# Root of the node degrees on GpSimd: one instruction ahead of the weight splits, or sixteen spread over the middle stage

## Chip, core and metric

One core of one Trainium2 chip runs the whole program in a single launch. The metric is the device time of that launch in microseconds (us), as the median of several runs. The engines are named as the profile names them: PE (TensorE, matmul), PEld (its weight loads), DVE (VectorE), ACT (ScalarE), POOL (GpSimd) and SP (SyncE, which here only issues transfers); POOLq and SPq are the queues of transfers that POOL and SP issue.

## What is computed

Two blocks, each a graph convolution and a mixture of experts, are applied to 128 graphs of 64 nodes with 128 channels (8192 rows):

```python
x = x + gnn0(layernorm(x), adj)
x = x + ffn0(layernorm(x))        # attention, then 8 experts, the best 2 of each row
x = x + gnn1(layernorm(x), adj)
x = x + ffn1(layernorm(x))        # 6 experts, the best 2 of each row

def gnn1(x, adj, weight, bias):
    d_inv_sqrt = (jnp.sum(adj, axis=-1) + 1e-05) ** (-0.5)
    adj_norm = d_inv_sqrt[..., :, None] * adj * d_inv_sqrt[..., None, :]
    support = jnp.einsum('bni,io->bno', x, weight)
    return jnp.einsum('bnm,bmo->bno', adj_norm, support) + bias
```

The change concerns only `d_inv_sqrt`, one number for each of the 8192 nodes.

## The kernel before

The program has three stages. Every stage treats rows in tiles of 128 (one row on each of the 128 partitions).

**First stage** (to about 325 us): layer norm, the first graph convolution, attention and the router of the 8 experts, over 16 groups of 4 tiles. It also sums the adjacency rows: `deg_all` is a 128x64 array, four columns a group, and holds the sum plus 1e-5. Each row is scattered into two slots in device memory (`slots_in`), by indirect transfers that POOL issues.

**Middle stage** (about 330 to 608 us): the 8 experts over 71 blocks of 256 slots. In iteration k PE transposes block k (L2207), does 18 matmuls for the hidden layer of block k-1 (L2195) and 12 for the output of block k-2 (L2232). DVE splits the weights in a high and a low part (`w_lo`, L1769), multiplies (`prod`, L1775 and L1778), and copies a finished block from PSUM into one of two buffers `ys` (L1752). That copy counts up the semaphore `y_copied`, and SP then stores `ys` into `slots_out`. Each `ys` buffer is used by every second block, so a copy waits until the store two blocks earlier has landed. The first 16 and the last iterations are written out, those between run in a loop; between the blocks DVE does small jobs for the stages around (L1790 to L1815 among them).

**Last stage** (from about 608 us, with a first part laid ahead into the last blocks): the second graph convolution and the six experts, over the same 16 groups. DVE reads `deg_all` there in `scale` (L1873, L1874), from 571.2 us on.

POOL runs its program in order and has three duties here. `last_group` issues the last scatters. `weights` loads the last stage's small weights (17 transfers, counted by `ld_w`), takes the root of `deg_all`, and splits three weights in a high part (L1494) and a low part (L1497). Then `sweep` goes through the last stage, and its function `gt` issues the gathers (L1517): eight indirect transfers a group that fetch rows of `slots_out`, each 128 rows of 512 bytes. Groups 0 and 1 gather during the middle stage, and their gathers wait on `y_copied`:

```python
pool.wait_ge(y_copied, 20 + n if g == 0 else 40 + n if n < 4 else LOOPED - 4 + n)
```

Here n counts the eight gathers of group g, and LOOPED is 60. LEAD, which the change uses, is 16; NG is 16 groups and TG 4 tiles. DVE needs group 0's rows in iteration 60 (`add0`, L1834). ACT, DVE and PE each wait once for `prepared` to be 8: DVE in iteration 60, PE and ACT at the start of the last stage's work.

## Time and profile before

| what | us |
|---|---|
| median of 3 runs | 952.45 |
| the runs | 951.75 to 954.82 |
| the profiled execution, its own time | 948.17 |
| its span, first to last instruction | 946.3 |
| mean granted TensorE clock in it, share of full speed | 0.965 |

The profile is of one execution. Its span is 1.9 us shorter than its own time, which is what lies around the first and last instruction. A timeline row gives the start, the duration, the engine, the line, the operation, and in brackets how long the engine had been idle and what it had waited for. The chain of waits follows the end of the program back from each piece of work to what released it.

### The profile page before, as it was taken

What the parts mean: (1) busy time and instruction counts of PE and PEld (TensorE: products, weight loads), DVE (VectorE), ACT (ScalarE), POOL (GpSimd) and SP (SyncE); (2) the same over time, 40 slices, a digit from 0 to 9 for tenths busy, and PEclk for the clock granted to TensorE, in tenths of its full rate; (3) what the DMA queues carried; (4) which work ended last, traced back from release to release, by engine and by line L of the source; (5) the groups of instructions that cost most, each with busy time, mean ns of one, the idle gap of its engine ahead of it and who ended that gap; (6) DMA issues with size and microseconds to landing.
All of it is one profiled execution on the core that took longest, in us unless ns stands there. A gap on an engine that the chain in (4) does not pass through costs nothing.

```text
span 946.3 us, 23508 instructions
## 1 busy us (share of the span) xinstructions
PE 860.0 (91%) x6650; PEld 684.7 (72%) x6651; DVE 728.5 (77%) x2864; ACT 552.4 (58%) x1167; POOL 431.3 (46%) x428
## 2 busy tenths in 40 slices
PE   5799889889886499999999999889999999999998
PEld 4688778778765389999999999755555555555553
DVE  4588788888764469877777788778888888888863
ACT  3488777767853255566565665355555555555554
POOL 3137767667655595013011002275666665566410
PEclk9999999999986599999999999999999999999999
DMA  5311211211200186666666665133444333344322
GB/s 170 100 36 52 69 45 50 61 47 47 95 32 29 33 241 179 164 176 180 167 171 170 172 173 146 38 108 107 130 157 127 110 111 109 106 137 146 118 78 90
DMA packets 102413, 105.94 MB, mean 112 GB/s; under 512 B 27102, under 2 KB 86384, under 8 KB 100176
## 3 DMA queue, kind: packets, MB, share of 16 engines
q1 hardware_dynamic: 91808, 86.36, 31.5%
q0 software_dynamic: 8880, 18.19, 6.2%
q10 hardware_dynamic: 1664, 0.66, 0.3%
q8 instruction: 28, 0.46, 0.2%
q14 instruction: 33, 0.27, 0.1%
HBM read 79.94 MB, written 25.23 MB: 111 GB/s over the span
## 4 chain that ended last, share of the span: by engine, by line
PE 32%; issue 15%; POOL 12%; DVE 4%; ACT 1%; DMA 1%; ACTq 0%; POOLq 0%; DVEq 0%; SPq 0%
PE banks L2195 15%; PE banks L2232 9%; POOL expert_rows L1517 9%; PE banks L2356 2%; PE banks L2207 2%; POOL rs_c L1535 1%; PE banks L2324 1%; PE banks L2348 1%; POOL xb_c L1527 1%; DMA slots_out<-ys 1%; PE banks L2264 1%; PE banks L2253 1%; DVE base_all L1891 0%; ACT h L1601 0%; DVE st_d L1899 0%
## 5 line engine op out<-in xcount | busy, mean ns | idle before, releaser
L1517 POOL DMA_INDIRECT expert_rows<-slots_out,slot_c x128 | 146.4, 1144 | 89.6 <-DVE ys L1752 58.4
L368 POOL DMA_INDIRECT slots_in<-flat,slot_now x120 | 120.3, 1003 | 39.1 <-issue 39.1
L2195 PE MATMUL banks<-xT_hi,w_hi 128*128 128x256 f32 (+1 forms) x426 | 125.7, 295 | 0.6 <-DVE w_lo L1769 0.4
L2195 PE MATMUL banks<-xT_hi,w_lo 128*128 128x256 f32 (+1 forms) x426 | 119.7, 281 | 0.0
L2195 PE MATMUL banks<-xT_lo,w_hi 128*128 128x256 f32 (+1 forms) x426 | 119.3, 280 | 0.0
L2232 PE MATMUL banks<-w_sb,prod 128*128 (+1 forms) x852 | 106.8, 274 | 3.2 <-DVE ys L1752 3.0
L2232 PEld LDWEIGHTS banks<-w_sb,prod 128*128 128x128 f32 (+1 forms) x852 | 101.0, 191 | 3.9 <-issue 3.8
L2195 PEld LDWEIGHTS banks<-xT_hi,w_hi 128*128 128x128 f32 (+1 forms) x426 | 75.1, 176 | 1.1 <-issue 1.1
L2195 PEld LDWEIGHTS banks<-xT_lo,w_hi 128*128 128x128 f32 (+1 forms) x426 | 75.4, 177 | 0.0
L2195 PEld LDWEIGHTS banks<-xT_hi,w_lo 128*128 128x128 f32 (+1 forms) x426 | 75.2, 177 | 0.0
L2324 PE MATMUL banks<-f_hi,ew_hi 128*128 128x512 f32 x96 | 65.5, 683 | 8.1 <-ACT h L1601 7.9
L1575 ACT ACTIVATE w_hi<-w_raw 128x684 fp32r<-128x684 f32 x71 | 54.9, 773 | 29.5 <-PE banks L2195 24.2
L1584 ACT ACTIVATE xT_hi<-banks,ln 128x256 fp32r<-128x256 f32 x71 | 33.7, 474 | 57.8 <-PE banks L2207 56.5
L1542 POOL TENSOR_TENSOR rs_d<-var_d,mhalf 128x4 f32<-128x4 f32 x16 | 17.9, 1119 | 99.8 <-DVE var_d L1915 99.5
L1769 DVE TENSOR_TENSOR w_lo<-w_raw,w_hi 128x684 fp32r<-128x684 f32 x71 | 61.3, 864 | 0.0
L1535 POOL TENSOR_TENSOR rs_c<-var_c,mhalf 128x4 f32<-128x4 f32 x16 | 20.7, 1292 | 83.3 <-DVE var_c L1867 81.8
L1608 ACT ACTIVATE flat<-banks,eb 128x512 f32<-128x512 f32 x64 | 43.8, 686 | 23.8 <-DVE ys L1943 14.2
L1752 DVE COPY ys<-banks 128x256 f32<-128x256 f32 x71 | 30.0, 422 | 34.0 <-PE banks L2232 31.5
L1590 ACT ACTIVATE act<-banks 128x512 f32<-128x512 f32 x71 | 42.6, 600 | 19.5 <-PE banks L2195 19.3
L1778 DVE TENSOR_TENSOR prod<-banks,act 128x512 f32<-128x512 f32 x71 | 48.9, 688 | 0.0
L1766 DVE SCALAR_TENSOR_TENSOR xT_lo<-banks,ln,xT_hi 128x256 fp32r<-128x256 f32 x71 | 34.2, 481 | 18.1 <-ACT xT_hi L1584 18.0
L349 POOL TENSOR_TENSOR rs_b<-var_b,mhalf 128x8 f32<-128x8 f32 x16 | 28.9, 1808 | 30.4 <-DVE var_b L607 30.1
(310 smaller groups left out, 2414.7 us busy)
## 6 DMA issues: line engine op xcount, KB each, us to landing
gate_bc<-gates_dram SPq DMA_DIRECT2D x16, 1536.0 KB
w_raw<-in_w SPq DMA_DIRECT2D x71, 342.0 KB
xs<-slots_in SPq DMA_DIRECT2D x71, 128.0 KB
slots_out<-ys SPq DMA_DIRECT2D x71, 128.0 KB
base_all<-in_x SPq DMA_DIRECT2D x16, 256.0 KB
out<-ob SPq DMA_DIRECT2D x16, 256.0 KB
slots_in<-zrow SPq DMA_DIRECT2D x20, 128.0 KB
adjt<-in_adj_t SPq DMA_DIRECT2D x32, 64.0 KB
```

The lines of the kernel that those rows point to most:

```text
L368: G.indirect_dma_start(out=slots_in, out_offset=bass.IndirectOffsetOnAxis(ap=slot_now0[p][:, n:n + 1], axis=0), in_=flat[p][:, n // 2, :], ...
L1517: G.indirect_dma_start(out=rows[p][:, n, :], out_offset=None, in_=slots_out[0:filled(g) * R, :], in_offset=bass.IndirectOffsetOnAxis(ap=sl ...
L1575: S.activation(w_hi[:, u % 2, :], w_raw[:, u, :], ACT.Copy).then_inc(w_hi_done, 1)
L1584: S.activation(xT_hi[:, u % 2, :], banks[0][:, 0:R], ACT.Copy, scale=ln[:, 1:2]).then_inc(hi_done, 1)
L1590: S.activation(act1[:, par, 0:2, :].rearrange("p c r -> p (c r)"), banks[1 + 3 * par][:, :], ACT.Silu).then_inc(silu_done, 1)
L1608: S.activation(h2[n % 3][:, :], banks[B_B[n]][:, :], ACT.Relu, bias=eb2[:, n:n + 1]).then_inc(per["rb"].sem, 1)
L1766: V.scalar_tensor_tensor(xT_lo[:, u % 2, :], banks[0][:, 0:R], ln[:, 1:2], xT_hi[:, u % 2, :].bitcast(f32), ALU.mult, ALU.subtract).then_i ...
L1769: V.tensor_tensor(w_lo[:, u % 2, :], w_raw[:, u, :], w_hi[:, u % 2, :].bitcast(f32), ALU.subtract).then_inc(w_lo_done, 1)
L1778: V.tensor_tensor(prod[:, par, 0:2, :].rearrange("p c r -> p (c r)"), banks[3 + 3 * par][:, :], act1[:, par, 0:2, :].rearrange("p c r -> p ...
L2195: last = T.matmul(banks[bank][0:m, half * R:(half + 1) * R], ww[:, par, n * HIDP + c * P:n * HIDP + c * P + m], xx[:, par, :], start=q == ...
L2232: last = T.matmul(banks[7][:, t * P:(t + 1) * P], prod[0:widths[c], par, c, t * P:(t + 1) * P], w2_sb[0:widths[c], bass.ds(e * (KC * C) + ...
L2324: last = T.matmul(banks[B_A[n]][:, :], ww[:, w], ff[p][:, :], start=q == 0, stop=q == 2)
```

## The change

The single root over all 64 columns (L1491) goes away. In its place, behind the last of the weight splits, stand 16 instructions of four columns each. Part n first waits until 16 + 2n blocks of the middle stage have been copied (`y_copied`), so one part goes with every second block, the last at the 46th copy. The counts on `prepared` shift by one, and the final one is still 8.

```diff
-                        G.tensor_tensor(deg_all[:, :], deg_all[:, :], mhalf[:, :], ALU.pow).then_inc(prepared, 1)
                         pool.wait_ge(ld_w, 16 * NW)
                         for high, w in ((ew1_hi, ew1), (rw1_hi, rw1), (eb3_hi, eb3)):
                             G.tensor_copy(high[:, :], w[:, :]).then_inc(prepared, 1)
-                        pool.wait_ge(prepared, 4)
+                        pool.wait_ge(prepared, 3)
                         for low, w, high in ((ew1_lo, ew1, ew1_hi), (rw1_lo, rw1, rw1_hi), (eb3_s, eb3, eb3_hi)):
                             G.tensor_tensor(low[:, :], w[:, :], high[:, :].bitcast(f32), ALU.subtract).then_inc(prepared, 1)
-                        pool.wait_ge(prepared, 7)
+                        pool.wait_ge(prepared, 6)
                         G.tensor_copy(eb3_s[0:16, :], eb3_hi[0:16, :].bitcast(f32)).then_inc(prepared, 1)
+                        for n in range(NG):
+                            part = slice(n * TG, (n + 1) * TG)
+                            pool.wait_ge(y_copied, LEAD + 2 * n)
+                            last = G.tensor_tensor(deg_all[:, part], deg_all[:, part], mhalf[:, part], ALU.pow)
+                        last.then_inc(prepared, 1)
                         pool.wait_ge(prepared, 8)
```

POOL's row of instructions at this place, before, from behind the last weight loads to the first gathers of the last stage (`eb`, `ew`, `rw` are the weights, `expert_rows` the gathered rows, `spare_c` a one-column instruction that only carries a wait; in brackets the semaphores waited for):

```order
L1491 TENSOR_TENSOR deg_all<-deg_all,mhalf 128x64
L1494 CAST ew_hi<-gate_bc 128x768 [waits ld_w1]
L1494 CAST rw_hi<-rw 128x128
L1494 CAST eb_hi<-eb 24x128
L1497 TENSOR_TENSOR ew_lo<-gate_bc,ew_hi 128x768 [waits prepared]
L1497 TENSOR_TENSOR rw_lo<-rw,rw_hi 128x128
L1497 TENSOR_TENSOR eb_s<-eb,eb_hi 24x128
L1499 CAST eb_s<-eb_hi 16x128 [waits prepared]
L1514 TENSOR_TENSOR spare_c<-mhalf 128x1 [waits st_slots1,pick,st_slots0,prepared]
L1517 DMA expert_rows<-slots_out,slot_c 128x128 [waits y_copied] x8
L1514 TENSOR_TENSOR spare_c<-mhalf 128x1 [waits pick,held,st_slots1,st_slots0]
L1517 DMA expert_rows<-slots_out,slot_c 128x128 [waits y_copied] x4
```

The same place on POOL with the change (its lines are numbered differently behind L1491):

```order
L1493 CAST ew_hi<-gate_bc 128x768 [waits ld_w1]
L1493 CAST rw_hi<-rw 128x128
L1493 CAST eb_hi<-eb 24x128
L1496 TENSOR_TENSOR ew_lo<-gate_bc,ew_hi 128x768 [waits prepared]
L1496 TENSOR_TENSOR rw_lo<-rw,rw_hi 128x128
L1496 TENSOR_TENSOR eb_s<-eb,eb_hi 24x128
L1498 CAST eb_s<-eb_hi 16x128 [waits prepared]
L1502 TENSOR_TENSOR deg_all<-deg_all,mhalf 128x4 [waits y_copied] x16
L1518 TENSOR_TENSOR spare_c<-mhalf 128x1 [waits st_slots1,pick,st_slots0,prepared]
L1521 DMA expert_rows<-slots_out,slot_c 128x128 [waits y_copied] x8
L1518 TENSOR_TENSOR spare_c<-mhalf 128x1 [waits pick,held,st_slots1,st_slots0]
L1521 DMA expert_rows<-slots_out,slot_c 128x128 [waits y_copied] x4
```

Two things moved: the weight splits now stand directly behind the loads, and sixteen waits on `y_copied` stand ahead of all twelve gathers that belong to the middle stage. The rows of the other engines are the same in both programs.

## Rows read from the trace of the kernel before

**Rows 1.** The page's first part: busy time, share of span, instructions.

```profile
PE 860.0 (91%) x6650; PEld 684.7 (72%) x6651; DVE 728.5 (77%) x2864; ACT 552.4 (58%) x1167; POOL 431.3 (46%) x428
```

**Rows 2.** Stretches: length; busy PE, PEld, DVE, ACT, POOL; clock; DMA share; GB/s.

```profile
350.00:360.00 10.00, 9.06 (x79) 8.86 (x78) 7.59 (x18) 5.40 (x11) 9.98 (x5) 1.00 0.86 265
...
420.00:430.00 10.00, 10.00 (x89) 10.00 (x88) 7.28 (x14) 5.91 (x11) 3.44 (x3) 1.00 0.71 193
...
510.00:520.00 10.00, 10.00 (x90) 10.00 (x88) 7.40 (x14) 6.10 (x11) 0.00 (x0) 1.00 0.62 159
```

**Rows 3.** Chain of waits, middle stage, in order of time: start, us, what.

```profile
346.90 7.99 DMA slots_out<-ys
...
364.85 2.13 PE banks L2195 x18
...
368.92 2.13 PE banks L2195 x18
372.61 2.13 PE banks L2195 x18
...
512.83 2.13 PE banks L2195 x18
516.52 2.13 PE banks L2195 x18
```

**Rows 4.** Timeline of POOL in the middle stage: start, duration, operation, idle before.

```profile
348.95 2.64 POOL L1490 DMA_DIRECT2D eb<-in_e_b  x5
351.61 10.60 POOL L1491 TENSOR_TENSOR deg_all<-deg_all,mhalf 128x64 f32<-128x64 f32 x1
362.17 0.82 POOL L1494 CAST ew_hi<-gate_bc 128x768 fp32r<-128x768 f32 x1
...
364.18 1.83 POOL L1497 TENSOR_TENSOR ew_lo<-gate_bc,ew_hi 128x768 fp32r<-128x768 f32 x1
...
408.13 0.20 POOL L1514 TENSOR_TENSOR spare_c<-mhalf 128x1 f32<-128x1 f32 x1 [40.93 <-DMA slots_out<-ys]
418.03 1.73 POOL L1517 DMA_INDIRECT expert_rows<-slots_out,slot_c  x1 [9.71 <-DVE ys L1752]
```

**Rows 5.** Timeline of DVE while POOL takes the root and splits weights.

```profile
358.80 0.86 DVE L1769 TENSOR_TENSOR w_lo<-w_raw,w_hi 128x684 fp32r<-128x684 f32 x1
...
361.99 0.41 DVE L1752 COPY ys<-banks 128x256 f32<-128x256 f32 x1
...
362.72 1.00 DVE L1769 TENSOR_TENSOR w_lo<-w_raw,w_hi 128x684 fp32r<-128x684 f32 x1
...
364.57 1.53 DVE L1793 CAST gate_bc<-slots_f 128x128 int32<-128x128 f32 x1
...
366.44 0.41 DVE L1752 COPY ys<-banks 128x256 f32<-128x256 f32 x1
...
372.44 0.21 DVE L1800 CAST gate_bc<-gate_bc 128x128 f32<-128x128 int32 x1
```

**Rows 6.** Timeline of DVE at the 16th and 46th copy and at iterations 60 and 63.

```profile
401.95 0.42 DVE L1752 COPY ys<-banks 128x256 f32<-128x256 f32 x1 [0.58 <-PE banks L2232]
...
512.76 0.42 DVE L1752 COPY ys<-banks 128x256 f32<-128x256 f32 x1 [0.68 <-PE banks L2232]
...
513.95 0.86 DVE L1769 TENSOR_TENSOR w_lo<-w_raw,w_hi 128x684 fp32r<-128x684 f32 x1
...
559.96 1.13 DVE L1834 SCALAR_TENSOR_TENSOR x2a<-expert_rows,gate_c,base_all 128x128 f32<-128x128 f32 x4
...
572.55 0.15 DVE L1874 TENSOR_TENSOR xscale<-rs_c,deg_all 128x4 f32<-128x4 f32 x1
```

**Rows 7.** POOL's groups by form: other roots of 128x4, with their means (ns).

```profile
L1535 POOL TENSOR_TENSOR rs_c<-var_c,mhalf 128x4 f32<-128x4 f32 x16 | 20.7, 1292 | 83.3 <-DVE var_c L1867 81.8 <-issue 1.4
...
L340 POOL TENSOR_TENSOR rs_a<-var_a,mhalf 128x4 f32<-128x4 f32 x16 | 16.5, 1030 | 33.7 <-DVE var_a L561 33.7
```

**Rows 8.** Transfers by issue: count, KB each, median us to landing.

```profile
eb<-in_e_b POOLq DMA_DIRECT2D x5, 3.0 KB, 5.8
```

## The prediction

> **What bounds the kernel now.** I read the page's busy times first, then a table of stretches through the middle stage, then the chain of waits, and last the timelines of POOL and DVE around the instruction that moves. The busy times [rows 1] show PE at 91% of the span and POOL at 46%, but an average says little: the change touches only the middle stage, so that stage must be read by itself. There, in the stretches of 10 us [rows 2], the reader is to see PE busy for 10.00 of 10.00 us at the full granted clock in 420 to 430 and in 510 to 520, and DVE at about 7.3. The chain of waits [rows 3] runs there through PE's 18 hidden matmuls of each block, one set every 3.69 us (372.61 - 368.92, and again 516.52 - 512.83). PE sets the pace, and anything on POOL or DVE counts only where it makes PE wait. The trace has two such places near the moved work. In the first, the chain goes through a store of `ys` of 7.99 us that began at 346.90 [rows 3], while the transfers' share was 0.86 [rows 2]; this is the loads' doing, and the change leaves the loads where they are. In the second, the step from 364.85 to 368.92 is 4.07 us instead of 3.69 [rows 3]: PE lost 0.38 us there.
>
> **Where the 0.38 us come from.** POOL is in its weight splits then: `ew_lo` runs from 364.18 to 366.01 [rows 4]. DVE started a small cast of 128x128 at 364.57 which took 1.53 us and so ended with POOL's subtraction, at 366.10; a cast of the same shape later took 0.21 us [rows 5]. DVE was thus held for about 1.3 us, its copy of `ys` slipped to 366.44 and ended at 366.85 [rows 5], and PE, which had finished its hidden matmuls at 364.85 + 2.13 = 366.98 and may not overwrite that bank any earlier than the copy allows, restarted late. The single root itself did no such thing: during its 10.60 us [rows 4] DVE's weight split at 358.80 took 0.86 us [rows 5], the same as at 513.95 when POOL is idle [rows 6].
>
> By the Trainium skill, "SBUF — State Buffer", section "SBUF: two separate sides", GpSimd and VectorE share one pair of ports as an exclusive lock, held for the whole instruction, against VectorE instructions in a two-port mode and against those with two SBUF inputs. The held cast agrees with that. The weight split, which has two SBUF inputs, doesn't: by the rule it would have had to wait until 362.2, and it ran at its usual 0.86 us inside the root. I go by the rows, and keep the rule for the second rival.
>
> **Part 1: the long root leaves 351.61 to 362.21.** It is 10.60 us of POOL time that nobody waits for: the readers of `deg_all` come at about 572 us [rows 6], and POOL was idle for 40.93 us behind the splits [rows 4]. By itself this is worth nothing. What it does is let the splits start earlier. Their loads bound this: the last were issued by 351.6 and land after a median of 5.8 us [rows 8], so at about 357; the splits then run from 357 to about 362 instead of 362.2 to 367.2. `ew_lo` comes 2.0 us behind the first cast (364.18 - 362.17) and so at about 359.0 to 360.9. DVE's small cast of 364.57 then meets no POOL work, ends at about 364.8, and the copy of `ys` comes about 1.3 us earlier, ahead of PE's need. **Gain 0.38 us.** The bounds: if the loads landed only just before 362.2 nothing moves, and the gain is 0; above it I can only reach 0.38, as PE has no other lost time there that hangs on the splits.
>
> At their new place the splits meet other DVE work: a weight split at 358.80 and then the copy at 361.99, which ends at 362.40 [rows 5]. PE needs that copy at 364.85 - 3.69 + 2.13 = 363.29, so DVE may be late by 0.9 us there. Beside POOL's first cast the weight split at 362.72 took 1.00 instead of 0.86 us [rows 5]: 0.14 us, which 0.9 covers. I take no cost, with an upper end below (rival 2).
>
> **Part 2: sixteen roots of four columns.** The nearest rows are the other roots of 128x4 on POOL: 1030 ns each in the first stage, 1292 in the last [rows 7]. That makes 16 x 1.03 = 16.5 to 16 x 1.29 = 20.7 us of POOL time in place of 10.6. Each starts right behind a `ys` copy; the parts lie two periods or 7.4 us apart and POOL is idle between. None is on the path. For the last I check what DVE does beside it: the copy ends at 513.18, the part runs to about 514.2 or 514.5, and DVE's weight split stands at 513.95 to 514.81 [rows 6], for PE's use at 516.52 [rows 3]. There are 1.7 us of room, more than a whole part. Cost 0. The added waits are on POOL alone: DVE already counts `y_copied` up, so it pays nothing for them.
>
> **Part 3: what is queued behind the new waits.** POOL works in order, so the eight gathers of group 0 and four of group 1 now stand behind the 46th copy. Before, group 0's began at 418.03 [rows 4] and went out one a block. Now POOL comes free at about 514.4. A gather occupied it for 1.73 us [rows 4], so twelve take 12 x 1.73 = 21 us, to 535, and twice that, to 556, if the gaps between them are as long as the gathers. DVE first needs group 0's rows, the first eight, at 559.96 [rows 6]: they are issued by 528, or by 542 with such gaps, and at least 18 us are left for the last to land. Group 1's other four gathers wait for the 60th copy (512.8 + 14 x 3.69 = 564.5) as before. So the order of the last stage's beginning stays, and the cost is 0 on that side.
>
> The other side of the burst is the transfers. With a gather every 3.7 us the share rose from 0.62 to 0.71 [rows 2]. Gathers every 1.8 us or so would add about twice that, to some 0.8, for 21 us or a little more. What could be late then is a store of `ys`. The 16th copy ended at 402.37 [rows 6] and POOL saw its store land at 408.13 [rows 4], 5.8 us later; the same buffer is wanted 7.0 us after a copy ends (2 x 3.69 - 0.4). So 1.2 us are free before DVE waits, and some 1.8 more before PE does (a copy ends at 513.18, its bank is needed at 512.83 + 2.13 = 514.96) [rows 3, 6]. Three us on a store in a stream at 0.8 is unlikely: the store that did hold PE up took 7.99 us at 0.86. Cost 0, upper end in rival 3.
>
> **The sum.** The profiled execution's span of 946.3 us becomes 945.9, and with the 1.9 us around it its own time 948.17 becomes 947.8. That execution was 4.3 us under the median of the runs, which spread over 3.1 us; I carry the difference over: 952.45 - 0.38 = 952.1 us.
>
> **Rivals.** The bound for a visible difference is 0.3%, or 2.9 us, about what a measurement of this kernel can tell from no change.
>
> Rival 1, more is freed. The root would have slowed DVE in ways these rows don't show, and its going would also shorten what PE lost behind the store of 346.90, which was about 0.94 us: PE was busy for 9.06 of the 10 us of 350 to 360 [rows 2]. Against it: DVE was waiting for a transfer there, not for POOL, and the weight split kept its 0.86 us. Both losses together give 1.3 us: 951.1. To be visible it would need a gain of 2.9 us for which I find no stretch. Chance 6%, mostly for what I can't see.
>
> Rival 2, the stall is moved and not removed. `ew_lo` at 359.0 would hold DVE's weight split of 358.80, or whatever follows, for up to its 1.83 us; DVE would then be 1.83 - 0.9 = 0.9 us late for PE. Net 0.9 - 0.38 = +0.5: 953.0 us. For it speaks the held cast; against it that in the rows a weight split lost only 0.14 us to a cast. By the rule on the shared ports this is the case to expect. Chance 25%; it stays within the bound.
>
> Rival 3, slower: the burst of gathers makes stores of `ys` late. It decides from a store landing more than 3 us later than now, at 8.8 us behind its copy. Each late store would cost PE about the 0.94 us of the earlier case; the burst covers 21 us or some six blocks, so up to 6 x 0.94 = 5.6 us, and four late stores make 3.8 us: 955.9. For it: the room is small, and transfers of two queues meet. Against it: 0.8 is under the 0.86 that was needed for one such stall. Chance 6%.
>
> Rival 4, the change doesn't do what it says: the splits don't move because their loads land late. Then the time is 952.45. It is part of "same", with 8%.
>
> **How the numbers follow.** My forecast, a gain of 0.38 us, has 55%, the rivals 6, 25, 6 and 8. Forecast and rivals 2 and 4 are all within 0.3% (88%); rival 1 gives the 6% for faster and rival 3 the 6% for slower. The costs reach from 951.1 to 955.9, but most of the range is the measurement: the runs before lay between 951.75 and 954.82 and the profiled one at 948.17. I put 949.5 to 955.0 around 952.1.
>
> **What would show it.** Right: `ew_lo` at about 359 to 361; the step of PE near 366 at 3.69 us; sixteen roots of 1.0 to 1.3 us, each behind a copy, with DVE's weight splits still at 0.86 us; twelve gathers between 514 and about 540; PE at 10.00 of 10 us all through 510 to 540; `add0` near 559.6 without a wait for rows. Wrong: a gap on PE at 359 to 364, a wait of a `ys` copy for a store in 515 to 540, or a DVE wait for gathered rows at iteration 60.

## Result and profile after

The changed kernel takes 961.6 us in the median of 10 runs (957.94 to 966.24), the kernel before 951.16 beside it (10 runs, 945.49 to 954.82): 1.0119 times as long, with an interval of 1.009 to 1.0147. I had forecast 952.1, between 949.5 and 955.0. The change is slower by some 10 us, and the profiled execution took 961.7 us with a span of 959.9 against 946.3.

The page's busy times hardly differ from those of before [rows 1]: PE is busy for 866.5 instead of 860.0 us, and POOL's 15 more instructions add 1.2 us.

```profile
PE 866.5 (90%) x6650; PEld 690.3 (72%) x6651; DVE 727.1 (76%) x2864; ACT 552.0 (58%) x1167; POOL 432.5 (45%) x443
```

The table of stretches has the columns of [rows 2] and shows the place. The stretch 510 to 520 is as before; then PE, which was busy all through 520 to 540 in the kernel before, loses 2.18 and 2.57 us in two stretches and stands at a lower granted clock for part of them: 0.50, which is 1.2 GHz, in 527 to 529, right behind a stretch in which it was busy for 0.62 of 2 us. The kernel before has in 520 to 540:

```profile
520.00:530.00 10.00, 10.00 (x88) 10.00 (x87) 7.61 (x15) 6.11 (x12) 0.00 (x0) 1.00 0.63 176
530.00:540.00 10.00, 10.00 (x89) 10.00 (x88) 7.23 (x14) 6.11 (x11) 0.00 (x0) 1.00 0.64 170
```

The changed kernel:

```profile
510.00:520.00 10.00, 10.00 (x89) 10.00 (x89) 7.13 (x14) 5.82 (x11) 3.87 (x5) 1.00 0.65 173
520.00:530.00 10.00, 7.82 (x54) 7.62 (x53) 3.01 (x6) 1.63 (x3) 8.00 (x9) 0.83 0.48 131
530.00:540.00 10.00, 7.43 (x34) 6.08 (x33) 3.88 (x8) 3.63 (x8) 2.41 (x3) 0.66 0.42 113
...
525.00:527.00 2.00, 0.62 (x3) 0.63 (x4) 1.17 (x3) 0.47 (x1) 1.39 (x3) 0.85 0.14 40
527.00:529.00 2.00, 2.00 (x11) 2.00 (x11) 0.55 (x1) 0.00 (x0) 1.83 (x3) 0.50 0.42 124
...
535.00:537.00 2.00, 1.77 (x9) 1.48 (x8) 2.00 (x5) 2.00 (x5) 0.00 (x0) 0.50 0.22 66
537.00:539.00 2.00, 2.00 (x11) 2.00 (x11) 1.17 (x3) 0.13 (x1) 0.00 (x0) 0.50 0.42 38
```

The chain of waits (start, length, what) gives the size. Where [rows 3] had one set of hidden matmuls every 3.69 us, the set of 518.37 is followed by that of 539.67 in three blocks: 21.30 us instead of 3 x 3.69 = 11.07, a loss of 10.2 us. The chain itself names the cause only as something that it can't follow, three times within six microseconds.

```profile
516.81 1.34 PE banks L2236 x12
...
518.37 0.72 PE banks L2199 x6
...
519.72 2.32 another core or an unknown queue
...
522.89 0.61 another core or an unknown queue
...
523.66 2.02 another core or an unknown queue
...
526.38 2.92 PE banks L2236 x12
...
539.67 2.35 PE banks L2199 x18
```

The timeline of POOL (start, duration, operation, idle before) says what ran then. It holds the splits at the start of the stage, the last of the sixteen roots, and twelve gathers, one every 1.32 to 1.50 us, of which the last ends at 533.02.

```profile
350.26 2.64 POOL L1490 DMA_DIRECT2D eb<-in_e_b  x5
359.76 0.83 POOL L1493 CAST ew_hi<-gate_bc 128x768 fp32r<-128x768 f32 x1 [6.86 <-DMA eb<-in_e_b]
...
361.15 2.45 POOL L1496 TENSOR_TENSOR ew_lo<-gate_bc,ew_hi 128x768 fp32r<-128x768 f32 x1
...
515.11 1.01 POOL L1502 TENSOR_TENSOR deg_all<-deg_all,mhalf 128x4 f32<-128x4 f32 x1 [6.48 <-DVE ys L1756]
...
517.04 1.20 POOL L1521 DMA_INDIRECT expert_rows<-slots_out,slot_c  x1 [0.33 <-issue]
518.54 1.02 POOL L1521 DMA_INDIRECT expert_rows<-slots_out,slot_c  x1 [0.30 <-issue]
...
532.01 1.01 POOL L1521 DMA_INDIRECT expert_rows<-slots_out,slot_c  x1 [0.30 <-issue]
```

The timeline of ACT in the same 18 us shows who waited. Each of these instructions reads a result of PE; in the kernel before, none of ACT's waits of the middle stage carries the releaser "remote", which means that no event in the records explains the release. The second activation of 519.83 or so came at 522.06, and from then on they came later and later, until all was there at 534.3, 1.3 us after the last gather.

```profile
519.12 0.60 ACT L1594 ACTIVATE act<-banks 128x512 f32<-128x512 f32 x1 [0.23 <-PE banks L2199]
522.06 0.38 ACT L1596 ACTIVATE act<-banks 86x256 f32<-86x256 f32 x1 [2.34 <-remote]
...
530.03 0.60 ACT L1594 ACTIVATE act<-banks 128x512 f32<-128x512 f32 x1 [3.81 <-remote]
534.31 0.38 ACT L1596 ACTIVATE act<-banks 86x256 f32<-86x256 f32 x1 [3.68 <-remote]
```

PE's own timeline gives the other side. The activation of 534.31 reads matmuls of which the last began at 523.21, so by PE's row it came 10.8 us behind their end (523.49). And PE was held itself: in its set of 529.38 to 536.1 it stood still five times, 2.36 us in all, between matmuls among which the program has no wait ("issue" is time in which an engine waited for nothing that the profile shows).

```profile
523.21 0.28 PE L2199 MATMUL banks<-xT_hi,w_lo 128*86 128x256 f32 x1
...
531.45 0.34 PE L2199 MATMUL banks<-xT_hi,w_hi 128*86 128x256 f32 x1 [0.92 <-issue]
```

DVE has the same two kinds of wait: its product of 523.60 and the copy of `ys` at 525.71 were held back by a result of PE, while its product of 522.47 followed ACT's end (522.44) at once. The copy is what PE then waited for, 2.18 us, until 526.38. Signals from ACT to DVE and from DVE to PE were prompt; those that leave PE were late.

```profile
522.47 0.42 DVE L1779 TENSOR_TENSOR prod<-banks,act 86x256 f32<-86x256 f32 x1 [2.29 <-ACT act L1596]
523.60 0.69 DVE L1782 TENSOR_TENSOR prod<-banks,act 128x512 f32<-128x512 f32 x1 [0.71 <-remote]
525.71 0.42 DVE L1756 COPY ys<-banks 128x256 f32<-128x256 f32 x1 [1.41 <-remote]
```

So the account of the span's 13.6 us is: 1.31 stood there ahead of the moved work (the loads of `eb` were issued at 350.26 instead of 348.95), 0.54 more had come by the copy of the 46th block (514.61 against 512.76), 10.4 came between that copy and iteration 60, where DVE's `add0` starts at 572.25 against 559.96 (12.29 - 1.85), and the rest behind it.

### The profile page after: what moved, and what is told of

It is laid out like the page before. It is cut to its first block, busy times and chain, and to the rows that moved or that the text cites. A ratio compares the mean times of both kernels' runs of the same rounds, so it can differ in the third digit from the quotient of the medians.

```text
span 959.9 us, 23523 instructions
## 1 busy us (share of the span) xinstructions
PE 866.5 (90%) x6650; PEld 690.3 (72%) x6651; DVE 727.1 (76%) x2864; ACT 552.0 (58%) x1167; POOL 432.5 (45%) x443
## 4 chain that ended last, share of the span: by engine, by line
PE 32%; issue 15%; POOL 12%; DVE 4%; ACT 1%; DMA 1%; another core or an unknown queue 1%; POOLq 0%; DVEq 0%; SPq 0%; ACTq 0%
PE banks L2199 14%; PE banks L2236 9%; POOL expert_rows L1521 9%; PE banks L2360 2%; PE banks L2211 2%; POOL rs_c L1539 1%; PE banks L2328 1%; PE banks L2352 1%; POOL xb_c L1531 1%; DMA slots_out<-ys 1%; PE banks L2268 1%; PE banks L2247 1%; PE banks L2257 1%; DVE base_all L1895 0%
## 5 line engine op out<-in xcount | busy, mean ns | idle before, releaser
L1521 POOL DMA_INDIRECT expert_rows<-slots_out,slot_c x128 | 141.0, 1102 | 36.9 <-issue 34.7
L368 POOL DMA_INDIRECT slots_in<-flat,slot_now x120 | 120.4, 1004 | 39.1 <-issue 39.1
L2236 PE MATMUL banks<-w_sb,prod 128*128 (+1 forms) x852 | 110.8, 281 | 6.0 <-DVE ys L1756 6.0
L2236 PEld LDWEIGHTS banks<-w_sb,prod 128*128 128x128 f32 (+1 forms) x852 | 104.4, 196 | 7.2 <-issue 7.0
L1502 POOL TENSOR_TENSOR deg_all<-deg_all,mhalf 128x4 f32<-128x4 f32 x16 | 16.2, 1010 | 133.6 <-DVE ys L1756 133.6
```

Source lines behind the costliest of these rows:

```text
L368: G.indirect_dma_start(out=slots_in, out_offset=bass.IndirectOffsetOnAxis(ap=slot_now0[p][:, n:n + 1], axis=0), in_=flat[p][:, n // 2, :], ...
L1521: G.indirect_dma_start(out=rows[p][:, n, :], out_offset=None, in_=slots_out[0:filled(g) * R, :], in_offset=bass.IndirectOffsetOnAxis(ap=sl ...
L2236: last = T.matmul(banks[7][:, t * P:(t + 1) * P], prod[0:widths[c], par, c, t * P:(t + 1) * P], w2_sb[0:widths[c], bass.ds(e * (KC * C) + ...
```

## The experiments

My theory after this reading: the gathers, issued on GpSimd one behind the other, make PE's signals late. The rivals: the sixteen waits and roots do it, the splits at their new place, the traffic of the gathers beside the weight loads, or their scattered rows. All ratios are to runs of the kernel before beside them.

**The roots without the burst.** The changed kernel, with each gather at its old block between the roots (`roots` is called ahead of each gather with that gather's block).

```diff
-                        for n in range(NG):
-                            pool.wait_ge(y_copied, LEAD + 2 * n)
...
+                    def roots(upto):
...
+                        while rooted[0] < NG and LEAD + 2 * rooted[0] <= upto:
```

> The sixteen roots stay, each behind its own copy count, but the gathers stand between them and go out at their old times (copies 20 to 27 and 40 to 43, one a block); the weight splits stay directly behind the loads. Theory A (the burst of twelve gathers costs the time): the loss is gone, 0.995 to 1.004 of the time before, PE at 10.00 of 10 us from 400 to 560. Theory B (the roots, their waits or the moved splits cost it): still 1.008 to 1.015.

Measured: 951.24 us, 1.0005 (0.9984 to 1.0026), and PE is busy for 10.00 of each 10 us from 400 to 560. The roots, their waits and the splits cost nothing that can be measured. What is left is the burst.

**The burst without the roots.** The kernel before, its long root in place, but the twelve gathers all behind the 46th copy.

```diff
-                                pool.wait_ge(y_copied, 20 + n if g == 0 else 40 + n if n < 4 else LOOPED - 4 + n)
+                                pool.wait_ge(y_copied, 46 if g == 0 or n < 4 else LOOPED - 4 + n)
```

> The kernel before with its single long root in its old place, but the eight gathers of group 0 and the first four of group 1 wait for the 46th copy, so they go out back to back. Theory A: as slow as the changed kernel, 1.008 to 1.016 of the time before, with PE stopped in 515 to 540. Theory B: within 0.3% of the time before.

Measured: 957.33, 1.0066 (1.0026 to 1.0106). The stretches 520 to 540 are those of the changed kernel in kind, PE at 8.08 and 8.28 of 10:

```profile
520.00:530.00 10.00, 8.08 (x70) 7.87 (x69) 4.19 (x8) 3.38 (x6) 8.00 (x9) 1.00 0.65 180
530.00:540.00 10.00, 8.28 (x57) 7.89 (x58) 6.04 (x13) 4.69 (x10) 2.56 (x3) 0.83 0.43 110
```

The burst alone costs, though less than the 1.008 to 1.016 that I expected: 6 us here and 10 with the change. The stretches say where the difference lies. In 520 to 540 PE stands still for 3.6 us here (20 - 8.08 - 8.28) and for 4.8 in the changed kernel, and the granted clock lacks 1.7 us of full speed (10 x 0.17) against 5.1 (10 x 0.17 + 10 x 0.34). By this estimate most of it is the time at the lower clock. Why the clock stayed low longer there, no run says; the other kernels with such a burst lose 0.6 to 1.5%.

**The same, elsewhere and earlier.** The kernel before, with only group 0's eight gathers in a row, all behind the 28th copy.

```diff
-                                pool.wait_ge(y_copied, 20 + n if g == 0 else 40 + n if n < 4 else LOOPED - 4 + n)
+                                pool.wait_ge(y_copied, 28 if g == 0 else 40 + n if n < 4 else LOOPED - 4 + n)
```

> The kernel before with its single long root; only group 0's eight gathers are changed: all wait for the 28th copy and go out back to back, at about 447 us, instead of one a block from 418. If every burst of gathers holds PE up in proportion to its length past the third or fourth, wherever it stands: about half of the 6 to 10 us that twelve cost, 1.003 to 1.006 of the time before, with PE stopped between 447 and 460. If the place near the 46th copy mattered: 0.997 to 1.002.

Measured: 957.77, 1.0058 (1.0027 to 1.0089). The loss moves with the gathers, which ran from 448.85 to 459.8: PE has 7.21 of 10 us in 450 to 460, and the late signals stand there too. Eight gathers cost as much here as twelve in the run before, so the loss isn't in proportion to their number.

```profile
460.97 0.47 ACT L1584 ACTIVATE xT_hi<-banks,ln 128x256 fp32r<-128x256 f32 x1 [3.60 <-remote]
```

**The gathers spread.** The changed kernel, roots and all, with one gather a block from the 46th copy on.

```diff
-                                pool.wait_ge(y_copied, 20 + n if g == 0 else 40 + n if n < 4 else LOOPED - 4 + n)
+                                pool.wait_ge(y_copied, 46 + n if g == 0 else 54 + n if n < 4 else LOOPED - 4 + n)
```

> The changed kernel, but the twelve gathers behind the roots wait for the copies 46 to 57, one a block, instead of going out back to back. Theory A, if it is their cadence: 0.996 to 1.004 of the time before. If late gathers cost time because the rows come too late or because of where in the stage they stand: 1.005 or more. Theory B: 1.008 to 1.015.

Measured: 950.18, 0.999 (0.9967 to 1.0013), with PE at 10.00 of 10 us from 510 to 550. All of the loss is gone with the order of everything else kept.

**Only the distance changed.** The changed kernel, with one spare root of 1 us ahead of each gather of the burst; the gathers still follow one another without a wait.

```diff
+                                if g == 0 or n < 4:
+                                    for m in range(1):
+                                        G.tensor_tensor(gap[:, g * 16 + n * 2 + m, :], mhalf[:, 0:TG], mhalf[:, 0:TG], ALU.pow)
```

> The changed kernel with one more root of 128x4 on a spare tile (about 1.0 us of GpSimd time, no data of use) ahead of each of the twelve gathers: one gather every 2.35 us or so instead of every 1.32, twelve in about 28 us. If PE is held up only while gathers come faster than something drains them: the loss of 10 us is gone or down to 3 us at most, 0.997 to 1.004 of the time before. If it is the number of gathers without a pause of a block: still 1.006 to 1.012.

Measured: 950.05, 1.0018 (0.999 to 1.0046) against 947.26 beside it. The timeline of POOL shows the distance at 2.35 instead of 1.32 us, and PE's stretch beside it has no gap:

```profile
518.00 1.09 POOL L1525 DMA_INDIRECT expert_rows<-slots_out,slot_c  x1 [0.19 <-issue]
519.12 1.05 POOL L1524 TENSOR_TENSOR gap<-mhalf 128x4 f32<-128x4 f32 x1
520.35 1.08 POOL L1525 DMA_INDIRECT expert_rows<-slots_out,slot_c  x1 [0.19 <-issue]
```

GpSimd is busier here than in the changed kernel (9.13 of 10 us in 520 to 530), so it isn't GpSimd's being busy that counts, but the indirect transfers behind one another.

**Four in a row.** The changed kernel with its gathers in fours, at the 46th, 50th and 54th copy.

```diff
-                                pool.wait_ge(y_copied, 20 + n if g == 0 else 40 + n if n < 4 else LOOPED - 4 + n)
+                                pool.wait_ge(y_copied, 46 + n // 4 * 4 if g == 0 else 54 if n < 4 else LOOPED - 4 + n)
```

> The changed kernel, but the twelve gathers go out four at a time, at the copies 46, 50 and 54, so one a block on average and four back to back. If only the mean rate counts: 0.997 to 1.003 of the time before. If a burst costs from its third gather on, as the trace of the changed kernel looks (the first late signal of PE came 2.7 us after the first gather): three short stops of 0.5 to 1.5 us each, 1.001 to 1.005.

Measured: 949.58, 1.0012 (0.9982 to 1.0041). The late signals are there, up to 1.74 us on ACT at 535.98, but PE stays at 10.00 of 10 us: the stage's buffers take up so much and no more.

**Is it the traffic?** The four kernels of this part and the next compute on other data than the reference: half of each weight is old, or the gathers fetch fixed rows or only half of theirs. First the changed kernel with half of each weight load from block 16 on:

```diff
-                            sp.dma_start(w_raw[:, u, :], w13[:, bass.ds(e * (2 * HIDP), 2 * HIDP)]).then_inc(ld_wr[u], 16)
+                            wide = 2 * HIDP if isinstance(k, int) and k < LEAD else HIDP
+                            sp.dma_start(w_raw[:, u, 0:wide], w13[:, bass.ds(e * (2 * HIDP), wide)]).then_inc(ld_wr[u], 16)
```

> The changed kernel, but from block 16 on only the first half of each block's weights is loaded (171 KB instead of 342; the other half is stale, so the experts' result is not the reference's). The transfers' share between the bursts falls from 0.62 to about 0.4. If the burst needs the blocks' loads beside it to hold PE up (transfers in sum): 0.996 to 1.003 of the time before. If gathers hold PE up by themselves: 1.006 to 1.014 as for the changed kernel.

Measured: 962.53, 1.0147 (1.0082 to 1.0211), PE at 6.33 of 10 us in 520 to 530 although the transfers' share just ahead was 0.46 instead of 0.65. Then the opposite, the twelve gathers as plain copies of 128 rows each, issued by GpSimd back to back:

```diff
-                            G.indirect_dma_start(out=rows[p][:, n, :], ...
+                            if isinstance(g, int) and (g == 0 or g == 1 and n < 4):
+                                pool.dma_start(rows[p][:, n, :], slots_out[n * P:(n + 1) * P, :]).then_inc(gathered[p], 16)
...
```

> The changed kernel, but the twelve gathers of the burst are plain copies of 128 fixed rows of 512 bytes, still issued by GpSimd back to back (groups 0 and 1 then work on other rows than the reference's). If the traffic of GpSimd's own queue beside the blocks' loads is the cause, whatever writes its addresses: 1.005 to 1.015 of the time before. If the indirect addressing is the cause: 0.996 to 1.004. A plain copy occupied GpSimd for about 0.6 us where a gather took 1.0 and 0.3 between, so the burst is also denser, 12 in about 8 us.

Measured: 950.98, 0.9988 (0.9958 to 1.0018). They went out in 6.8 us instead of 16, drove the share to 0.81, and PE did not notice:

```profile
516.58 4.43 POOL L1522 DMA_DIRECT2D expert_rows<-slots_out  x8
...
521.16 2.17 POOL L1522 DMA_DIRECT2D expert_rows<-slots_out  x4
```

So neither the load of the transfers nor GpSimd's queue as such does it.

**Is it the rows?** The changed kernel with the burst's gathers reading rows 0 to 255 in order, and with gathers of 64 rows each.

```diff
-                                                 in_offset=bass.IndirectOffsetOnAxis(ap=slot_now[p][:, n:n + 1], axis=0),
+                                                 in_offset=bass.IndirectOffsetOnAxis(ap=straight[:, n % 2:n % 2 + 1] if early else slot_now[p][:, n:n + 1], axis=0),
```

> The changed kernel, but the twelve gathers of the burst read rows 0 to 255 in order through an index tile that holds the row numbers (groups 0 and 1 then work on other rows than the reference's). Still indirect, at the same cadence, on neighbouring rows. If what counts is that they are indirect: 1.006 to 1.014 of the time before and PE stopped in 515 to 540. If it is the scattered rows in device memory: 0.996 to 1.004.

```diff
-                            G.indirect_dma_start(out=rows[p][:, n, :], ... ap=slot_now[p][:, n:n + 1] ...
+                            some = P // 2 if isinstance(g, int) and (g == 0 or g == 1 and n < 4) else P
+                            G.indirect_dma_start(out=rows[p][0:some, n, :], ... ap=slot_now[p][0:some, n:n + 1] ...
```

> The changed kernel, but each of the twelve gathers of the burst fetches 64 rows instead of 128 (the other half of the rows is zero, so groups 0 and 1 are not the reference's). If the number of rows asked for in a time is what holds PE up: 0.997 to 1.004 of the time before, provided that a gather of half the rows still takes GpSimd about 1 us. If it is the number of gathers, or GpSimd's work on one: 1.006 to 1.014 as before.

Measured: 963.03, 1.0149 (1.0075 to 1.0222), and 961.59, 1.0109 (1.0056 to 1.0162). Neither order nor number of the rows matters: a gather of 64 rows takes GpSimd 0.95 us instead of 1.01, the distance is 1.26 us, and PE has 4.77 of 10 us in 520 to 530. The Trainium skill ("Perfetto Trace Analysis", section "DMA Instruction — SWDGE (GPSIMD)") says that the profile's end of such an instruction is when the last descriptor has been written, and not when the data have moved. The nearly equal durations for 64 and 128 rows agree as far as they aren't the time of the data.

**A place where the kernel before has it.** In the first stage GpSimd issues eight indirect scatters for each group (L368), three of them in a row at the end of a step, and there the kernel before has the same waits. The waits of 0 to 330 (engine, line, releaser: us in total, times, longest):

```profile
ACT v_diag L445 <- remote: 22.6, 9, 3.7
...
DVE rden L687 <- remote: 18.5, 9, 3.8
```

The longest of the nine, by the timelines of PE, POOL and ACT: the products that both wait for ended at 199.29, the last scatter at 201.95, and both readers started at 202.57, 3.3 us behind PE. In the other eight the readers start 1.5 to 2.4 us behind PE's products, while the group's last scatters are being issued.

```profile
198.08 1.21 PE L1109 MATMUL banks<-v_diag,prT 128*64 128x66 f32 x32
```
```profile
200.98 0.97 POOL L368 DMA_INDIRECT slots_in<-flat,slot_now  x1 [0.30 <-issue]
```
```profile
202.57 0.38 ACT L445 ACTIVATE v_diag<-banks 64x256 f32<-64x256 f32 x1 [3.71 <-remote]
```

The kernel before, then, with a spare root ahead of the seventh and of the eighth scatter of each group (`rest` is a root of constants, 128x4, on a tile that nobody reads):

```diff
+                        rest(0, g[5])
                         sc(2, but_last(g[5]), p[5])
+                        rest(1, g[5])
                         sc(7, but_last(g[5]), p[5])
```

> The kernel before, with one 1.0-us root of constants on a spare tile ahead of the seventh and of the eighth scatter of each group of the first stage. There, in the kernel before, the results of PE's `y` products (L1109) reach VectorE (`rden`) and ScalarE (`v_diag`) late in nine groups: at 202.57, 3.3 us after the last of these products (199.29) and 0.6 us after the last scatter ended (201.95). My theory, that GpSimd's indirect transfers issued back to back keep PE's signals back: the waits called remote (22.6 us of ScalarE at `v_diag`, 18.5 us of VectorE at `rden`) shrink to under half, and the nine groups give back up to 2 us each, 5 to 18 us in all, so 934 to 946 us, unless GpSimd's longer step (2 us more, against 1.8 to 2.9 us of idle at `rs_a`) takes a part of it. The rival, that these waits are something else than the middle stage's: they stay as they are, and the time is that of before or up to 5 us above it.

Measured: 936.98 us, 0.9879 (0.9842 to 0.9916). Thirty-two instructions that compute nothing make the kernel 1.2% faster. The waits called remote at `rden` and `v_diag` are gone but for one of 2.69 us, and `v_diag` now follows PE by 0.4 us: here the products ran from 194.20 to 195.41. DVE comes to `rden` at 196.10 from other work and doesn't wait.

```profile
195.81 0.38 ACT L452 ACTIVATE v_diag<-banks 64x256 f32<-64x256 f32 x1 [0.87 <-PE banks L1116]
```

A step of the stage, from one group's first scatter to the next over ten groups, fell from 17.18 to 16.60 us, and 5.8 us over ten groups is not all of the 13 us: the last steps, at the stage's end, became shorter too (the last group's scatters begin at 313.65 instead of 329.80). There, too, the kernel before shows PE itself held beside the scatters: a set of 64 small products (L1058), among which the program has no wait, lasts from 270.34 to 277.40 with seven stops. The same set at 205 takes 1.25 us, and with the spare roots those of the last steps take 2.5 and 0.9 us.

```profile
205.04 1.25 PE L1058 MATMUL banks<-k_rot,q_rot 32*64 32x64 f32 x64
```

**More and less of it.** Five spare roots a group, one ahead of every scatter that followed another; one; and two short sums in place of the roots:

```diff
+                        rest(2, g[5])
                         sc(1, but_last(g[5]), p[5])
+                        rest(3, g[5])
                         sc(4, but_last(g[5]), p[5])
...
+                        rest(4, g[5])
                         sc(3, but_last(g[5]), p[5])
```

> As the one with two spare roots, but with five in a group, so that no scatter of the first stage follows another without an instruction of 1 us or more between. My theory: the late signals go altogether, as they did in the middle stage with a root between each two gathers; but GpSimd's step grows by 5.2 us, from some 13 us of work to 18 in a period of 17.5, so GpSimd may become the bound of a group: between 932 us (all of the 18.5 us given back) and 960 us (a period 0.7 us longer than now in 15 groups). The rival: the waits stay, and 5 us a group on GpSimd makes it 960 us or more.

Measured: 984.76, 1.0349 (1.0307 to 1.0391). This is far above the 932 to 960 us that I expected. No late signal is left, but now DVE waits for GpSimd, and the step is 19.75 us: GpSimd has become the bound.

```profile
DVE lg L740 <- POOL rr L358: 37.9, 14, 4.5
```

```diff
-                        rest(1, g[5])
```

> The kernel before with one 1.0-us spare root a group, ahead of the seventh scatter alone. With two of them the time was 936.98 and GpSimd's step 16.4 us with no idle time, so GpSimd had become the bound of a group. If the late signals go with one as well, GpSimd's step is 1.2 us shorter in some 14 groups: 920 to 935. If two scatters in a row (2.6 us) ahead of the release of `y` are enough to keep it back, some of the remote waits come back, and it is 937 to 948.

Measured: 942.2, 0.9917 (0.9885 to 0.9949). The step is the shortest of all, 16.09 us, and no remote wait is left at `rden` and `v_diag`, but two of 5.14 and 4.44 us turned up at `mx` in the stage's last steps.

```diff
-                            G.tensor_tensor(gap[:, bass.ds(g * 5 + k, 1), :], mhalf[:, 0:1, :], mhalf[:, 0:1, :], ALU.pow)
+                            G.tensor_tensor(gap[:, bass.ds(g * 5 + k, 1), :], mhalf[:, 0:1, :], mhalf[:, 0:1, :], ALU.add)
```

> The kernel with two spare instructions a group, but each a sum of 128x4 numbers (about 0.19 us, by `spare` of L367) in place of the root of 1.0 us. If any other instruction between two indirect transfers is enough, the late signals go and the time is as with one root less or better: 920 to 935. If it is the time between two transfers that counts, the distance grows only from 1.33 to some 1.5 us, the remote waits stay, and it is 945 to 955.

Measured: 943.57, 0.9931 (0.9897 to 0.9964). A sum takes 0.22 us and widens the distance from 1.33 to 1.41 us. That is neither of the two outcomes: of the remote waits at `rden` and `v_diag` one each is left (1.7 and 2.2 us), but at another result of PE, `rank`, there are now ten of 1.4 to 1.8 us where the kernel before has three, so a signal is still late.

```profile
DVE rank L803 <- remote: 15.5, 10, 1.8
```

Whether it is time or another instruction in between that counts stays open; a microsecond between two transfers did away with the effect each time that it stood between all of them.

**The change made harmless, and both together.** The changed kernel with one gather a block and the two spare roots of the first stage.

> The changed kernel with its twelve gathers one a block from the 46th copy on, and with the two spare roots a group of the first stage. Each alone gave 0.999 and 0.988 of the kernel before; they touch different stages: 936 to 939, 0.984 to 0.991 of before. If the middle stage's roots do give the 0.38 us that I forecast once the burst is gone, it stands at the lower end, but no run here can tell that from none.

Measured: 939.1, 0.9889 (0.9848 to 0.993). It beats both kernels, and so does the one with the two spare roots alone; the roots in sixteen pieces add nothing that can be measured.

**Gaps in the last steps too.** One or two spare roots a group as above, and in the last five steps of the first stage one ahead of nearly every scatter.

```diff
+                    def late(g):
+                        return g[5] if g[0] is None else None
...
+                        rest(2, late(g))
                         sc(1, but_last(g[5]), p[5])
```

> The kernel before with one spare root a group ahead of the seventh scatter, and, in the last five steps of the first stage, where GpSimd has no other groups' work between the scatters, a spare root ahead of all but the first and the fourth scatter. With one root a group the step was the shortest of all (70.98 to 231.88 in ten steps, 16.09 us, against 17.18 before and 16.60 with two), but the total was 942.2, and the trace showed remote waits of 5.14 and 4.44 us at `mx` in the stage's last steps, behind bursts there. If those bursts are the cause, the gaps there give it back: 928 to 937. If the last steps are bound by something else, it stays at 938 to 946.

> The same with two spare roots a group in the steady steps. It had 936.98 without the gaps in the last steps and one remote wait of 2.69 us there: 930 to 937 if the bursts in the last steps cost something, 936 to 940 if not.

Measured: 951.44, 0.9968 (0.9937 to 0.9999), and 955.68, 1.0005 (0.9974 to 1.0036), both far above what I expected. The late signals of the first stage are all gone, but GpSimd is at work without a pause in these steps, which last 17.6 to 17.8 us each, and my edit also left six spare roots behind the last group, 5.93 us ahead of the scatters that the middle stage waits for. What the bursts in the last steps cost by themselves is therefore not settled.

## Why the prediction was wrong

**Part 1, the long root.** It missed. The splits moved up as I said, by less: POOL waited 6.86 us for its loads and began at 359.76, where I had worked out 357 (with 1.3 us of the difference already there). But the gain of 0.38 us did not come. `ew_lo` took 2.45 us instead of 1.83 [rows 4] and met DVE's comparison of 128x1024, which took 1.93 us; before, beside the long root, it took 1.56 (L1790 there). The copy of `ys` behind it ended late, and PE's two small matmuls (L2211) stand 4.28 us apart there, 0.59 us over the 3.69.

```profile
360.51 1.56 DVE L1790 TENSOR_TENSOR gate_bc<-slots_f,cst 128x1024 f32<-128x1024 f32 x1
```
```profile
362.75 1.93 DVE L1794 TENSOR_TENSOR gate_bc<-slots_f,cst 128x1024 f32<-128x1024 f32 x1
364.61 0.41 DVE L1756 COPY ys<-banks 128x256 f32<-128x256 f32 x1
```
```profile
362.42 0.38 PE L2211 MATMUL banks<-cst,xs 128*128 128x128 f32 x2
365.26 1.60 PE L2236 MATMUL banks<-w_sb,prod 128*128 x12 [0.33 <-DVE ys L1756]
366.70 0.38 PE L2211 MATMUL banks<-cst,xs 128*128 128x128 f32 x2
```

That is rival 2, the stall moved and not removed, and of its price of 0.5 us net some 0.2 were paid (0.59 - 0.38). By the rule on the shared ports of the Trainium skill ("SBUF — State Buffer", section "SBUF: two separate sides"), by which the instruction that starts first keeps them, this was the case to expect. The trace agrees in kind: the comparison began behind `ew_lo` and took 0.37 us longer than before, and `ew_lo`, which began at 361.15, 0.10 us behind a weight split with two SBUF inputs, took 0.62 us longer while the split ran its usual 0.86. The split inside the long root [rows 5] goes against the rule all the same. All of it is far under what a measurement tells.

**Part 2, sixteen roots at no cost.** It held: 16 of them, 1010 ns each and 16.2 us in all, at the lower end of what I took from [rows 7], and PE is busy throughout beside them. The run with the roots between the gathers shows the zero by itself.

```profile
L1502 POOL TENSOR_TENSOR deg_all<-deg_all,mhalf 128x4 f32<-128x4 f32 x16 | 16.2, 1010 | 133.6 <-DVE ys L1756 133.6
```

**Part 3, the burst: this is the step that failed.** I saw that twelve gathers would stand in a row, and priced them at nothing, as POOL time that nobody waits for and as transfers whose share would rise to some 0.8. The first is true (they were done by 533, 39 us ahead of `add0`), and the second did not happen: the share fell to 0.48 and 0.42, as PE and with it the stage's loads and stores stopped. The burst costs through a third thing that I had no term for: while it runs, PE's signals come late, PE itself stands still between matmuls, and its clock falls behind the pauses. Instead of nothing this cost 10.4 us. That the burst does it is shown: the loss comes with the burst alone, moves with it, and goes away when the same gathers stand 2.35 us apart or one a block. How it does it is not.

My duration of a gather was wrong in the direction that mattered. The 1.73 us of [rows 4] were of a gather that had waited; back to back they take 1.01 us and follow one another every 1.32.

**Rival 3** had the place and the sign, with 6%, and the wrong mechanism: no store of `ys` was waited for, and plain copies that load the queues more cost nothing. Its price, 3.8 to 5.6 us, was half of the 10.4 measured. The range ended at 955.0, short even of that rival's 955.9.

**What I could have read.** The trace of before had the price. The 22.6 and 18.5 us of waits called remote in the first stage stand beside other indirect transfers in a row, and every one of the nine ends within 1.6 us of the end of its group's last scatter, ahead of it or behind. I had read the middle stage alone because the change is there, and took a gather that stands by itself as the nearest row for twelve in a row.

## What to carry to other kernels

Where a change lines up instructions that stood apart, look in the same trace for another place where that kind already stands in a row, whatever the stage, and read what the other engines do there. A wait that no record explains is a row like any other: if it comes again and again at the same line, find out what runs on all the other engines when it ends. In the first two stages of this kernel indirect transfers on GpSimd are best kept a microsecond apart or in groups that the buffers can absorb, with other work or even with work for nothing between them, as long as GpSimd doesn't become the bound.

## What the runs showed of the hardware

While GpSimd issued indirect transfers every 1.3 us or so in the first two stages, the signals that leave PE came late: one instruction of ACT waited for up to 5.6 us so (with rows in order and with 64 rows), and in the changed kernel all was there again 1.3 us behind the last gather. PE's own matmuls were held too, up to 0.92 us at a time in the changed kernel. Plain copies from the same queue every 0.55 us don't do that. Signals from ACT to DVE and from DVE to PE stayed prompt: in the changed kernel and in five other runs with such a burst PE starts its output matmuls 0.25 us or so behind the end of the late copy of `ys`. SP was held too: a load of `xs` that waits for PE's transposes was issued at 525.88, where its neighbours come every 3.7 us or so.

```profile
518.54 0.37 SPq L1410 DMA_DIRECT2D xs<-slots_in  x1
...
525.88 0.37 SPq L1410 DMA_DIRECT2D xs<-slots_in  x1
```

Twelve and eight in a row had a cost in the middle stage and four had none; in the first stage a group's eight, with only two roots among them, had one. It isn't so everywhere: in the last stage of the kernel before, five gathers stand in a row at the same distance (from 609.21 on), and no wait called remote stands there. PE's matmuls follow one another every 0.23 us there (609.82, 610.05) and every 0.12 in the middle stage; whether that matters, no run tells. The number of rows, their order and half of the weight loads made no difference beyond the spread among kernels with the same burst (0.6 to 1.5%). What it is in the chip that the signals of PE and the issue of indirect transfers share, and why the last stage doesn't show it, no run here tells.

A second thing is the price of a stop. The granted clock fell to 0.50 behind PE's pauses (527 to 529 and 535 to 539), and PE's twelve output matmuls then took 2.92 us in the chain instead of 1.34: two such sets alone lost 2 x 1.58 = 3.2 us. Of the 10.2 us that PE lost from 518.37 to 539.67, 2.4 are waits for DVE's copy (2.18 and 0.23), 2.4 are its stops without a wait, and the other 5.5 or so are matmuls that took longer, most of them at 0.50. More than half is thus not the waiting, but what came behind it.
